# Wavelet attention and spectral filter on 8 cores: VectorE's side work before the scaling of heads, fine pairs of 16 neighbouring rows, residuals added in rows

## The diff under test

Six things are different. VectorE scales the heads of unit n - 3 last in a step, after the side work. ScalarE makes the coarse weights, the first term of each mixture of bands 1 and 2, the first terms of the three coarse mixtures, and the quarter of the coarse low band. The six later coarse terms take one step each (10 to 15), and the mixture of fine band 2 moves from steps 12 to 14 to steps 16 to 18. A pair of fine rows holds 16 neighbouring rows, stored by four DMAs and loaded back by one (before: one store, two loads of 8 rows). The residuals of bands 0 and 1 are added in rows, between the last scalings of heads; that of band 2 is added quarter by quarter, each quarter followed by its sums and differences of neighbouring columns (before: these were made for all channels, and bands 1 and 2 were added to them). At the end of the loop, ScalarE's last exponentials come before the copy of an attended unit, and TensorE's last transposes come before outputs.

```diff
 def stores_of(pair):
-    return 1 if seg.rows else 2 * seg.parts
+    return (4 if seg.fine else 1) if seg.rows else 2 * seg.parts
...
-BAND_MIX_STEPS = {1: 1, 2: 12}
+BAND_MIX_STEPS = {1: 1, 2: 16}
...
+COARSE_MIX_STEPS = {10: (0, 1), 11: (0, 2), 12: (1, 1), 13: (1, 2), 14: (2, 1), 15: (2, 2)}
...
-COARSE_WEIGHT_STEPS = {8: 0, 9: 1, 10: 2, 11: 3}
+COARSE_WEIGHT_STEPS = {5: 0, 6: 1, 7: 2, 8: 3}
...
-        fine_out = dram("fine_out", [BANDS, 4, 4, PART, CH])
+        fine_out = dram("fine_out", [BANDS, 4, 16, LINES, CH])
...   # SyncE: load of a pair of rows, store of a pair, load of its attention
-                        src = fine[band].rearrange("i (wh j l) c -> wh j i (l c)", wh=2, j=4)[part][j]
+                        src = fine[band].rearrange("i (j part l) c -> part j i (l c)", part=2, j=4)[part][j]
...
-                    sp.dma_start(fine_out[band][j].rearrange("r p c -> p r c"), lines(ring[:, 0:PART])).then_inc(done, 16)
+                    for part in range(4):
+                        dst = fine_out[band][j][CHUNK * part:CHUNK * (part + 1)].rearrange("s q c -> q s c")
+                        sp.dma_start(dst, lines(ring[QUARTER * part:QUARTER * (part + 1), 0:PART])).then_inc(done, 16)
...
-                for part in range(2):
-                    row = HALF * n + QUARTER * part + 8 * j
-                    src = fine_out[band][j].rearrange("s (part cp q) c -> part cp s (q c)", part=2, cp=2)[part]
-                    sp.dma_start(att_fine[row:row + 8, m], src).then_inc(s_fload[band], 16)
+                row = HALF * n + 16 * j
+                sp.dma_start(att_fine[row:row + 16, m], fine_out[band][j].rearrange("s q c -> s (q c)")).then_inc(s_fload[band], 16)
...   # VectorE
-                if d:
+                if d == 1 and k >= PIECES:
+                    dve.wait_ge(s_bandmix0, g)
+                elif d:
                     dve.wait_ge((s_mix0, s_mix1)[d - 1], k + 1)
...
-            def coarse_weights(part): ...        # to ScalarE, below
...
+            def coarse_mix(g, d):
+                dve.wait_ge((s_cmix0, s_cmix1)[d - 1], g + 1)
+                bands = [bands_coarse[:, k] for k in range(1, 1 + BANDS)]
+                mix_term(mixed_coarse[:, 1 + g], bands, 1, d, g).then_inc((s_cmix0, s_cmix1, s_cmixed)[d], 1)
...
-            def add_attention(): ...             # band 0, all channels, in step 47
-            def neighbouring_columns(dj): ...    # sums and differences, all channels
-            def add_to_columns(m, dj, chans): ...
+            def add_attention(band, chans=slice(0, CH)):
+                n, m = places[band]
+                of = lambda a: lines(half_rows(a, n)[:, m])[:, :, chans]
+                given = of(res_fine) if n else lines(half_rows(high, 0)[:, band])[:, :, chans]
+                return nc.vector.scalar_tensor_tensor(out=of(res_fine), in0=of(att_fine), scalar=GAIN_FINE, in1=given, op0=ALU.mult, op1=ALU.add)
+
+            def last_columns(k):
+                chans = slice(CH // PIECES * k, CH // PIECES * (k + 1))
+                add_attention(2, chans).then_inc(s_last, 1)
+                dve.wait_ge(s_last, k + 1)
+                for dj, op in enumerate((ALU.add, ALU.subtract)):
+                    last = nc.vector.tensor_tensor(columns[:, dj, :, chans], lines(res_fine[:, 0])[:, :, chans], lines(res_fine[:, 1])[:, :, chans], op)
+                last.then_inc(s_lohi, 1)
 
             def unit_step(n):
                 if segment_of(n):
                     scores_less_max(n)
                 if pair_at(n, SCALE) is not None:
                     variances(pair_at(n, SCALE))
-                if segment_of(n - 3):
-                    scale_heads(n - 3)
                 ...                              # side work
+                if segment_of(n - 3):
+                    scale_heads(n - 3)
...
-            for n in range(-4, STEPS + 3):
+            for n in range(-4, STEPS):
...
+            dve.wait_ge(s_fload[0], 16 * 4)
+            add_attention(0).then_inc(s_fres, 1)
+            scale_heads(STEPS - 3)
+            dve.wait_ge(s_fload[1], 16 * 4)
+            dve.wait_ge(s_highmove, 32)
+            add_attention(1).then_inc(s_fres, 1)
+            scale_heads(STEPS - 2)
+            scale_heads(STEPS - 1)
...
-            for g in (0, 1):
-                add_trend(HEAD_GROUPS + g)
-            add_to_columns(0, 1, slice(0, CH)).then_inc(s_added, 1)
-            for g in range(HEAD_GROUPS + 2, GROUPS - 1):
+            for g in range(HEAD_GROUPS, GROUPS - 2):
                 add_trend(g)
...
             for k in range(PIECES):
-                last_attention(k)
-                if k == 1:
-                    add_trend(GROUPS - 1)
+                last_columns(k)
+                if k < 2:
+                    add_trend(GROUPS - 2 + k)
...   # ScalarE
+            def coarse_weights(part):
+                rows, cols = slice(CH * part, CH * (part + 1)), slice(AUG * part, AUG * part + CH)
+                act.wait_ge(s_wcenter, 2)
+                copy(w_score[rows, LOW, :, rows], by_head(low_weights[rows, 0:PART]), KD ** -0.5)
+                copy(w_out[rows, LOW, :, cols], w_centered[rows, LOW]).then_inc(s_wcoarse, 1)
+
+            def first_terms(bands, mixed, level, g):
+                share = mix[:, level, BANDS * g:BANDS * g + 1]
+                return nc.scalar.activation(mixed, bands, ACT.Identity, scale=share)
...
+                if n == STEPS - 1:
+                    exponentials(n)
                 if segment_of(n - 2):
                     copy_attended(n - 2)
...
+                if n in COARSE_WEIGHT_STEPS:
+                    coarse_weights(COARSE_WEIGHT_STEPS[n])
+                for g, step in BAND_MIX_STEPS.items():
+                    if n == step:
+                        act.wait_ge(s_mixscale, 1)
+                        act.wait_ge(s_high, PIECES)
+                        first_terms(high[:, 0], mixed_fine[:, g], 0, g).then_inc(s_bandmix0, 1)
+                if n == COARSE_STEP + 3:
+                    act.wait_ge(s_cbands, 1)
+                    copy(mixed_coarse[:, 0], bands_coarse[:, 0], 0.25).then_inc(s_cmixed, 1)
+                    for g in range(BANDS):
+                        first_terms(bands_coarse[:, 1], mixed_coarse[:, 1 + g], 1, g).then_inc(s_cmix0, 1)
...   # TensorE, after the loop
-            outputs(STEPS - 3, 0)
-            outputs(STEPS - 3, 1)
             pe.wait_ge(s_sub, 2 * STEPS)
             mode_dft_product(HEAD_GROUPS)
             transposed_weights(STEPS - 1)
+            outputs(STEPS - 3, 0)
+            outputs(STEPS - 3, 1)
             attended(STEPS - 2)
```

More of the change, by code:

```diff
@@ L138 @@
 SYNTHESIS_STEP = last_unit(pair_of(True, QUARTER, BANDS, 0)) + 6
-RESIDUAL_STEP = last_unit(pair_of(True, HALF, 0, 3)) + 7
-COLUMN_STEP = STEPS - 1
+COARSE_MIX_STEPS = {10: (0, 1), 11: (0, 2), 12: (1, 1), 13: (1, 2), 14: (2, 1), 15: (2, 2)}
 MODE_STEPS = {-4: 0, -2: 1}
@@ L332, in half_image @@
         s_cbands = sem("s_cbands")
+        s_bandmix0 = sem("s_bandmix0")
         s_cmix0 = sem("s_cmix0")
@@ L397, in half_image @@
         s_fres = sem("s_fres")
-        s_added = sem("s_added")
-        s_cols = sem("s_cols")
+        s_last = sem("s_last")
         s_lohi = sem("s_lohi")
@@ L808, in center_weights @@
                                                scalar=-1.0 / CH, in1=src, op0=ALU.mult, op1=ALU.add).then_inc(s_wcenter, 1)
[L810 to L816, removed]
             def coarse_work(step):
@@ L826, in coarse_work @@
                     split_columns(coarse_sum[:, :], bands[0:2])
+                elif step == 2:
                     dve.wait_ge(s_cdiff, 1)
                     split_columns(coarse_diff[:, :], bands[2:4]).then_inc(s_cbands, 1)
[L829 to L837, removed]
+            def coarse_mix(g, d):
+                dve.wait_ge((s_cmix0, s_cmix1)[d - 1], g + 1)
+                bands = [bands_coarse[:, k] for k in range(1, 1 + BANDS)]
+                mix_term(mixed_coarse[:, 1 + g], bands, 1, d, g).then_inc((s_cmix0, s_cmix1, s_cmixed)[d], 1)
             def synthesis_work(step):
@@ L912, in unit_step @@
                     center_weights(HIGH)
-                if n == min(COARSE_WEIGHT_STEPS):
+                if n == min(COARSE_WEIGHT_STEPS) - 1:
                     center_weights(LOW)
-                if n in COARSE_WEIGHT_STEPS:
-                    coarse_weights(COARSE_WEIGHT_STEPS[n])
                 for g, step in BAND_MIX_STEPS.items():
-                    if step <= n < step + BANDS:
+                    if step < n < step + BANDS:
                         mix_fine(PIECES - 1 + g, g, slice(0, TILE), n - step)
-                if COARSE_STEP <= n:
-                    coarse_work(n - COARSE_STEP)
+                coarse_work(n - COARSE_STEP)
+                if n in COARSE_MIX_STEPS:
+                    coarse_mix(*COARSE_MIX_STEPS[n])
                 synthesis_work(n - SYNTHESIS_STEP)
[L923 to L931, removed]
```

(22 more changed lines are left out.)

## What the kernel has to compute

```python
for _ in range(LEVELS):
    w = _dwt2(cur); hps.append(w[..., C:]); cur = w[..., :C]
cur = cur + STRENGTH * _axial_mhsa(cur, lp_p)
for l in reversed(range(LEVELS)):
    hp = hps[l]; gain = STRENGTH * DECAY ** (LEVELS - 1 - l)
    mixed = jnp.einsum('gd,bhwdc->bhwgc', mix_ws[l], hp.reshape(B, H2, W2, G, C))
    att = _axial_mhsa(batched(mixed), hp_p)
    cur = _idwt2(jnp.concatenate([cur, hp + gain * att], axis=-1))
# _axial_mhsa, for axis in (1, 2): layernorm, Q K V of 4 heads,
#   softmax(Q K / sqrt(32)) V, projection back to 32 channels
trend = _moving_average(x, 25)
xs = rfft(x - trend, axis=1)[:, :64]
out = trend + irfft(einsum('bmnc,cmk->bknc', xs, w_real + 1j * w_imag), n=128)
```

## Baseline

| what | before |
|---|---|
| time, median of 3 runs (lowest to highest) | 306.44 us (306.2 to 308.46) |
| profiled execution: its time; span of its slowest core | 304.83 us; 303.1 us |
| spans of the 8 cores | 299.2 to 303.1 us |
| busy: TensorE, VectorE, ScalarE, GpSimd | 260.9, 240.4, 186.2, 145.8 us |
| chain that ended last, by engine | PE 68%, issue 11%, DVE 9%, POOL 4%, DMA 4% |
| stretch 73 to 98 us (units 8 to 12): busy PE, DVE, ACT, POOL | 18.97, 21.25, 12.06, 8.51 of 25.0 us |
| stretch 115.4 to 155 us (coarse columns) | 37.91, 26.25, 26.19, 20.28 of 39.6 us |
| stretch 215 to 268 us (fine rows) | 49.09, 46.05, 38.17, 28.71 of 53.0 us |
| stretch 268 to 303.1 us (the end) | 24.50, 24.95, 10.04, 8.45 of 35.1 us |
| last store into fine_out: issue; last two loads landed | 286.65 us, 0.46 us to issue; 293.34 us |

### Its profile

The page is one execution under the profiler, slowest core; times in us unless marked ns, Lnnn a source line. Parts: engine busy times, 40 slices in busy tenths (PEclk is TensorE's granted clock), DMA queues, the critical chain, the costliest instruction groups (busy, mean ns, idle before and its releaser), DMA issues.

```text
span 303.1 us, 13642 instructions; the slowest of 8 cores (299.2 to 303.1 us)
## 1 busy us (share of the span) xinstructions
PE 260.9 (86%) x5736; PEld 223.7 (74%) x5736; DVE 240.4 (79%) x437; ACT 186.2 (61%) x384; POOL 145.8 (48%) x226
## 2 busy tenths in 40 slices
PE   0897699986958889989999999999889999868864
PEld 0786578865756778778888888988779888757763
DVE  2899989899797996666677978657668899877875
ACT  2935567764635757665767778866668878636112
POOL 5374345583333564554654536556346656317400
PEclk9999979999889999999999999999999999979999
DMA  6960000731010001111112221222212211121103
GB/s 144 217 109 2 4 2 2 140 41 15 10 16 11 12 12 22 15 15 17 16 23 35 39 50 48 37 56 44 42 31 69 56 29 34 28 54 29 36 28 138
DMA packets 36248, 13.09 MB, mean 43 GB/s; under 512 B 31355, under 2 KB 33915, under 8 KB 36188
## 3 DMA queue, kind: packets, MB, share of 16 engines
q1 hardware_dynamic: 36188, 12.22, 20.3%
HBM read 6.71 MB, written 4.19 MB: 36 GB/s over the span
## 4 chain that ended last, share of the span: by engine, by line
PE 68%; issue 11%; DVE 9%; POOL 4%; DMA 4%; ACT 2%; SPq 1%; POOLq 0%; DVEq 0%
PE ps_pair L1214 14%; PE ps_score L1259 14%; PE ps_out L1305 14%; PE ps_score L1243 11%; PE ps_pair L1287 11%; PE ps_pair L1198 3%; DMA x_rows<-in_x 2%; DVE mixed_fine L697 1%; POOL head_pairs L654 1%; DVE high L689 1%; DVE row_sums L882 1%; DMA x_rows<-fine_out 1%; DVE high L716 1%; DMA fine_out<-out_ring 1%; POOL x_centered L627 1%
## 5 line engine op out<-in xcount | busy, mean ns | idle before, releaser
L971 ACT ACTIVATE prob_t<-ps_score 128x512 f32<-128x512 f32 x84 | 46.7, 595 | 42.9 <-PE ps_score L1259 42.9
L1259 PE MATMUL ps_score<-wide_in,prob 128*128 128x128 f32 x336 | 48.6, 288 | 17.2 <-issue 15.0
L1305 PE MATMUL ps_out<-w_out,u_t 128*128 128x132 f32 x384 | 60.5, 282 | 2.6 <-DVE by_head L795 1.2
L765 DVE TENSOR_REDUCE row_max<-ps_score 128x8 f32<-128x512 f32 x72 | 49.2, 683 | 12.4 <-PE ps_score L1243 12.4
L1214 PE MATMUL ps_pair<-z_t,w_score 128*128 128x128 f32 x384 | 55.3, 288 | 2.1 <-issue 1.1
L1259 PEld LDWEIGHTS ps_score<-wide_in,prob 128*128 128x128 f32 x336 | 39.2, 147 | 21.8 <-issue 21.3
L1305 PEld LDWEIGHTS ps_out<-w_out,u_t 128*128 128x128 f32 x384 | 51.7, 195 | 3.5 <-issue 2.4
L1243 PEld LDWEIGHTS ps_score<-z_t,q_t 32*64 32x64 f32 x3072 | 38.0, 132 | 19.5 <-issue 19.0
L1214 PEld LDWEIGHTS ps_pair<-z_t,w_score 128*128 128x128 f32 x384 | 47.4, 194 | 6.5 <-issue 1.9
L767 DVE TENSOR_TENSOR prob<-ps_score,row_max 128x512 f32<-128x512 f32 x72 | 49.8, 692 | 2.5
L1243 PE MATMUL ps_score<-z_t,q_t 32*64 32x64 f32 (+1 forms) x3072 | 44.5, 230 | 4.2 <-issue 2.5
(11 more groups left out here) (106 smaller groups left out, 293.3 us busy)
## 6 DMA issues: line engine op xcount, KB each, us to landing
x_rows<-in_x SPq DMA_DIRECT2D x8, 256.0 KB, 6.7
fine<-out_ring SPq DMA_DIRECT2D x48, 32.0 KB, 2.0
x_in<-fine SPq DMA_DIRECT2D x24, 64.0 KB, 2.5
out<-row_diffs SPq DMA_DIRECT2D x4, 256.0 KB, 2.3
fine_out<-out_ring SPq DMA_DIRECT2D x12, 64.0 KB, 1.8
x_rows<-fine_out SPq DMA_DIRECT2D x24, 32.0 KB
coarse_rows<-low SPq DMA_DIRECT2D x4, 128.0 KB, 3.2
x_rows<-high SPq DMA_DIRECT2D x2, 256.0 KB, 4.5
```

Of the source, the lines that this page charges most:

```text
L765: nc.vector.tensor_reduce(most[:, slots], src[:, slots], AX.X, ALU.max).then_inc(s_max, 1)
L971: copy = lambda out, src, scale=1.0: nc.scalar.activation(out, src, ACT.Copy, scale=scale)
L1259: last = nc.tensor.transpose(ps_score[:, half, PART * k:PART * (k + 1)], prob[:, u % 2, col:col + PART], identity)
L1305: last = mm(ps_out[:, head // 2, HEAD_OUT * (head % 2):HEAD_OUT * (head % 2 + 1)], u_t[:, u % 2, PART * head:PART * (head + 1)], w_out[:, ...
```

## Measured

Faster: a run takes 5.1% less time than it did.

| what | before | after |
|---|---|---|
| time, median (lowest to highest) of 4 runs each | 306.32 us (305.68 to 308.46) | 290.94 us (290.66 to 292.12) |
| ratio after to before, 95% interval | | 0.9494 (0.9441 to 0.9547) |
| spans of the 8 cores | 299.2 to 303.1 us | 286.2 to 290.3 us |
| busy: TensorE, VectorE, ScalarE, GpSimd (page of the slowest core) | 260.9, 240.4, 186.2, 145.8 us | 258.4, 224.2, 191.0, 138.5 us |

The kernel is 5.1% faster, some 15.4 us, where about 6 us were forecast. The two lines here are part 4 of the page of after: the chain of work that ended last, by engine, and its first lines of the kernel. The share of "issue" fell from 11% to 6%.

A forecast was written before the change was run, and what follows sets the result against it. The prediction took TensorE, starved by VectorE, as the limit in the loop. Its terms, 6 + 2 + 1 - 2.8, about 6 us won, gave 300.4 us, with a range of 295.0 to 304.8 us.

The forecast's parts named there:

- where the stall is and what ends it: TensorE's transposes wait for VectorE's first subtraction, which follows side work after the scaling of heads; 15.0 us in ten places.
- the term for the loop: Loop, 73 to 115.4 us: side work moved into VectorE's idle time and reduced wins 6 of 8.0 us of transpose waits.
- The room that the prediction saw in the units behind: The short units were said to have room for the last fine mixture moved into them; no separate size given.
- the residual that left the loop: A residual of 1.47 us leaves the loop, where a wait of 2.95 us followed it: 2 us won.
- the end: After the loop, more work on the quarters loses 2 us and more stores lose 0.8 us.
- more work on the last four quarters of the channels: After the last load, each quarter takes one addition and two column operations instead of two additions: 2 us lost.
- more stores: Four stores instead of one, at 0.46 us to issue, less one load issue of 0.6 us: 0.8 us lost.
- exponentials moved ahead of a copy: ScalarE's last exponentials move ahead of a copy: about 1 us won.
- strongest way to slower: Second band's residual waits for its load, holding last outputs; column operations slow: end loses 6 us, loop gives 3: 309.5 us.

## Review

### Why the prediction was right on the side and wrong on the size

The forecast was 300.4 us (295.0 to 304.8), faster. The kernel took 290.94 us against 306.32 us, a ratio of 0.9494 (0.9441 to 0.9547).

**The main cause.** TensorE had stood still in units 2 to 16 for VectorE, which did side work before the maxima that free the banks of the transposes. The change puts that work into VectorE's wait for TensorE's outputs, and makes it smaller. On the median core TensorE's idle time in these units fell from 11.4 to 2.9 us, and its products took 64.2 instead of 66.1 us, at a granted clock of 1.00 instead of 0.96: the units took 66.7 instead of 77.4 us, 10.7 of the 13.0 us between the median spans. Both parts are needed for all of it, though in these units either alone wins more than half. With the old order put back alone the kernel took 297.4 us (ratio 0.9677), with VectorE's old work put back alone 300.25 us (0.9762), with both put back 306.2 us (0.9984), no faster than before. The Trainium skill states in "PSUM — Partial Sum Buffer", section "Engine vs sequencer instructions", that VectorE's queue is strictly first in, first out. This case's traces agree: three mixing terms of 2.32 us that stood ahead of a maximum in VectorE's program held TensorE's transposes for 3.13 us, though the scores were there.

**Right: where the stall is and what ends it.** The prediction read it from the idle time of 15.0 us that the profile gives ahead of the transposes; 2.3 us are left.

**Wrong: the size of the term for the loop.** The prediction added up TensorE's waits for its transposes between 73 and 115.4 us to 8.0 us and took 6 us of them as won. This was the step that failed.

- It counted only waits after 73 us, and a share of them. Units 2 to 9, where 3.1 us of such waits are listed, gave another 2.8 us (36.4 to 33.6 us), and units 9 to 16 gave 7.7 us (40.9 to 33.2 us).
- It counted waits alone, and no clock. This mattered on some cores only. In units 2 to 16 before the change the slowest core took 79.5 us at a mean granted clock of 0.94, its products 68.0 us; another core kept the full clock, its products took 63.7 us, and its units still 76.8 us. By this comparison the clock cost up to 2.7 us; the core that had lost nothing to it still won 10.1 us (76.8 to 66.7 us).
- It left out the inverse wavelet of the coarse level in units 41 to 47. No wait is listed against it, but it lengthened every unit. With the old order alone put back these units took 30.8 us, with the new order 28.0 us: 2.8 us that no term of the sum had.

Together the loop gave 13.5 us (10.7 + 2.8) where 6 us stood in the sum. The room that the prediction saw in the units behind was there: with a fine mixture moved into them, units 16 to 36 took 93.6 instead of 93.5 us.

**Nearly right: the residual that left the loop.** It was put at 2 us; with only the end and the residuals of the change kept, units 41 to 47 took 30.8 instead of 32.2 us: 1.4 us.

**Right in total by luck, wrong in its parts: the end.** A net loss of 1.8 us was forecast: 2 us for more work on the last four quarters of the channels, 0.8 us for more stores, less 1 us for exponentials moved ahead of a copy (no run shows this 1 us by itself). The stretch from unit 47 to the end grew from 34.5 to 35.9 us. The last quarters did grow as said: an addition took 0.42 us and two column operations 1.06 us, about 7 us with the two trends between them (278.82 to 285.98 us) where 5.1 us had been. The loss from the stores did not show: before, VectorE had waited 1.1 to 2.1 us on every core for the last load, and TensorE 2.1 to 3.0 us with it; after, neither waits for that load on any core. (With the wait that follows here taken away, one of the eight cores still waits for it, 1.4 us.) What lengthened the end was another wait, which the prediction named only as its strongest way to slower and left out of the sum: the residual of band 1 waited 3.5 us for its load ahead of the scaling of unit 46. TensorE waited 3.55 us with it and then ran its next groups in nearly twice the time. With this one addition moved behind the last scaling the kernel took 288.0 us, a ratio of 0.9343 (0.9266 to 0.9420): 4.6 us faster than the change by the two ratios, and the end shorter (32.0 us) than before the change.

**Open.** With VectorE's old work put back the time was 8.2 us above the full change by the two ratios, of which units 2 to 16 explain 4.5 us. The rest was lost by the slowest cores in units 41 to the end, in part in waits of TensorE inside a group of scores for which the profile names no releaser. Each of them ended 1.3 to 1.5 us after a 16 KB transfer on an instruction queue had landed, which points at the loading of instructions; no run tests it.

### What to carry to other kernels

Where an engine alternates between work that others wait for and side work, put the side work directly ahead of its own longest wait, and cut it into pieces that fit into that wait; a piece that is too long only moves the stall. When a stall is to go, sum the starved engine's idle time over all the stages that the edit touches, compare the lengths of like units with and without side work (a unit can be longer with no wait listed), and add what its clock loses behind long waits only as far as cores that kept the full clock were faster. A wait on a late load does not belong ahead of work that the last chain needs.

### What the runs showed of the hardware

The granted clock fell behind some waits of two to three microseconds, which I had not counted. Before the change TensorE waited 2.33 us near 73 us and 3.13 us near 86 us; the two stretches behind show 0.54 and 0.56, close to the lower of the two levels, 1.2 GHz (columns as in the stretches above, core 7 before):

```profile
74.90:78.60 3.70, 3.64 (x28) 2.63 (x29) 2.46 (x5) 1.20 (x2) 0.00 (x0) 0.54 0.13 18
...
89.00:92.60 3.60, 3.54 (x36) 2.82 (x36) 2.22 (x5) 1.20 (x2) 0.00 (x0) 0.56 0.07 9
```

Eight transposes took 1.80 and 1.94 us there, 1.06 us at the full clock. Not every such wait did it: core 5 of the same kernel waited the same 2.33 and 3.13 us, and its eight transposes took 1.06 us both times; with both parts undone, core 0 waited the same 3.13 us and its eight transposes took 1.06 us.

GpSimd's sum of heads took 0.73 us alone and 1.64 us (1.63 to 1.64 us on the eight cores) beside VectorE's addition of 1.21 us (L861, two operands from SBUF) at the end of the changed kernel. The Trainium skill states in "SBUF — State Buffer", section "Who interferes with whom", that a VectorE instruction with two inputs in SBUF contends with a GpSimd instruction that reads SBUF; this trace agrees, with 0.9 us more for that one.
